# First attention of a hybrid block: scores two steps behind the projection, division through logarithm and exponential

### What is the reference?

```python
x = x + attn_a(layernorm(x)); x = x + ffn(layernorm(x))
x = x + attn_b(layernorm(x)); x = x + ffn(layernorm(x))

def attn_a(x):                      # x: 4 x 1024 x 256, 16 heads of 16
    q, k = elu(x @ Wq.T + bq) + 1, elu(x @ Wk.T + bk) + 1
    v = x @ Wv.T + bv
    numerator = einsum('bhtd,bhtde->bhte', q, cumsum(einsum('bhtd,bhte->bhtde', k, v), axis=2))
    denominator = einsum('bhtd,bhtd->bht', q, cumsum(k, axis=2))
    out = numerator / maximum(denominator, 1e-6)[..., None]
    return out @ Wo.T + bo
```

### What was edited?

A lag LM is put in between: GpSimd makes `qm` two steps behind the normalisation, and the scores and all that follows come one step later, so that the pipeline has 38 steps. `phi` and `vz` have four buffers in place of two. The order on each engine is changed. The division moves to the step after the sums: VectorE bounds the denominators, ScalarE takes `exp(-ln(den))` with one table loaded by hand, VectorE corrects this with one Newton step (two products) and multiplies by the sums. TensorE makes the values right behind the projection, and the output projection and logits between the two halves of the scores. The routing's placement (18 instructions) comes in one step in place of two. Core of the diff:

```diff
-    LX, LA, LB, LC, LD, LE = 0, 1, 2, 3, 4, 5
+    LX, LA, LM, LB, LC, LD, LE = 0, 1, 2, 3, 4, 5, 6
...
-        phi = B.sb("a_phi", [P, 2, 4, P])
+        phi = B.sb("a_phi", [P, 4, 4, P])
...
-        vz = B.sb("a_vz", [P, 2, 2 * PR, 80])
+        vz = B.sb("a_vz", [P, 4, 2 * PR, 80])
...
+                    if live(LX):
+                        i = it
+                        at_least(pool, ln_chain, 3 * i + 3)
+                        pool.tensor_tensor(rstd[:, par:par + 1], mv[:, par, 1:2], core.minus_half[:, :], ALU.pow).then_inc(ln_rstd, 1)
                     if live(LC):
                         i, q = it - LC, (par + LC) % 2
...
                         at_least(pool, x_chain, 4 * i + 4)
                         pool.tensor_tensor(rstd2[:, q:q + 1], mv2[:, q, 1:2], core.minus_half[:, :], ALU.pow).then_inc(r_rstd, 1)
-                    if live(LX):
-                        i = it
-                        at_least(pool, ln_chain, 3 * i + 3)
-                        pool.tensor_tensor(rstd[:, par:par + 1], mv[:, par, 1:2], core.minus_half[:, :], ALU.pow).then_inc(ln_rstd, 1)
-                    if live(LA):
...
+                    if live(LM):
+                        i, q = it - LM, (par + LM) % 2
                         at_least(pool, phi_ready, i + 1)
                         at_least(pool, s_psum, 8 * (i - 1))
                         for half in range(2):
...
+                act.add_instruction(mybir.InstLoadActFuncSet(name=nc.get_next_instruction_name(), engine=mybir.EngineType.Activation, act_func_set_id=6))
...
+                    if live(LC):
+                        i = it - LC
+                        act.wait_ge(o_chain, 3 * i + 1)
+                        act.activation(ln[:, :], den[:, :], ACT.Ln).then_inc(ln_ready, 1)
+                        act.wait_ge(ln_ready, i + 1)
+                        at_least(act, o_ready, i)
+                        act.activation(rec[:, :], ln[:, :], ACT.Exp, scale=-1.0).then_inc(seed_ready, 1)
...
-                    at_least(pe, s_ready, 2 * min(max(it - LB, 0), NT) if isinstance(it, int) else 2 * (it - LB))
-                    at_least(pe, v_ready, min(it - LA, NT) if isinstance(it, int) else it - LA)
-                    if live(LC):
-                        i, q = it - LC, (par + LC) % 2
...
-                        for k in range(KD):
-                            ins = pe.matmul(b_y, oT[:, q, k, :], wo[:, k, :], start=(k == 0), stop=(k == KD - 1))
-                        ins.then_inc(y_psum, 1)
-                    if live(LE):
-                        i = it - LE
...
-                        for k in range(KD):
-                            ins = pe.matmul(b_logits, xrT[:, k, :], rw[:, k, :], start=(k == 0), stop=(k == KD - 1))
-                        ins.then_inc(logits_psum, 1)
+                    at_least(pe, s_ready, 2 * min(it - LB, NT))
+                    at_least(pe, x_chain, 4 * min(it - 1 - LC, NT - 1) + 1)
+                    at_least(pe, logits_read, it - LE)
+                    if u == (DONE + 3) % GT and live(LE + GT + 2):
+                        routing.wait_counts_taken(pe, turn - 1 - (DONE + 3) // GT)
...
                         i, q = it - LB, (par + LB) % 2
                         at_least(pe, qm_ready, i + 1)
-                        scores(i, q, 0)
+                        scores(q, (u - LB) % 4, 0)
...
+                        if live(LB):
+                            at_least(pe, s_ready, 2 * (it - LB) + 1)
+                        at_least(pe, v_ready, i)
+                        for k in range(KD):
+                            ins = pe.matmul(b_v, turned[:, par, 0, k, :], wv[:, k, :], start=(k == 0), stop=(k == KD - 1))
+                        ins.then_inc(v_psum, 1)
...
-                            carried(u, q)
+                            carried((u - LB) % 4)
...
-                        if live(LC):
-                            at_least(pe, x_chain, 4 * (it - LC) + 1)
-                        if live(LE):
-                            at_least(pe, logits_read, it - LE + 1)
+                        at_least(pe, v_ready, min(it - LA + 1, NT))
+                    if live(LC):
+                        i, q = it - LC, (par + LC) % 2
+                        at_least(pe, o_ready, i + 1)
+                        for k in range(KD):
+                            ins = pe.matmul(b_y, oT[:, q, k, :], wo[:, k, :], start=(k == 0), stop=(k == KD - 1))
+                        ins.then_inc(y_psum, 1)
+                    if live(LE):
+                        i = it - LE
+                        at_least(pe, xrT_ready, i + 1)
...
-                            routing.wait_counts_taken(pe, turn - 1)
-                        scores(i, q, 1)
+                            routing.count(pe, turn - 1, b_counts)
+                        for k in range(KD):
+                            ins = pe.matmul(b_logits, xrT[:, k, :], rw[:, k, :], start=(k == 0), stop=(k == KD - 1))
+                        ins.then_inc(logits_psum, 1)
+                    if live(LB):
+                        i, q = it - LB, (par + LB) % 2
+                        scores(q, (u - LB) % 4, 1)
...
-                    if live(LA):
...
-                        for k in range(KD):
-                            ins = pe.matmul(b_v, turned[:, par, 0, k, :], wv[:, k, :], start=(k == 0), stop=(k == KD - 1))
-                        ins.then_inc(v_psum, 1)
...
-                        routing.vector(dve, turn - 1, routing.PLACE[k - 4])
-                    if u == DONE + 3 and k < 10 and live(LE + GT + 2):
-                        routing.vector(dve, turn - 1, routing.PLACE[8 + k])
+                        for n in routing.PLACE[18 * (k - 4) // 8:18 * (k - 3) // 8]:
+                            routing.vector(dve, turn - 1, n)
...
+                    if live(LC):
+                        i, q = it - LC, (par + LC) % 2
+                        dve.wait_ge(o_psum, i + 1)
+                        at_least(dve, seed_ready, i)
+                        dve.tensor_scalar(den[:, :], b_o[:, 256:512], DEN_EPS, None, ALU.max).then_inc(o_chain, 1)
+                    route(1, u, turn, live)
                     if live(LB):
                         mask(it - LB, 0)
-                    route(1, u, turn, live)
                     if live(LC):
                         i, q = it - LC, (par + LC) % 2
+                        dve.wait_ge(seed_ready, i + 1)
+                        dve.tensor_tensor(off[:, :], den[:, :], rec[:, :], ALU.mult).then_inc(o_chain, 1)
+                        dve.wait_ge(o_chain, 3 * i + 2)
+                        dve.scalar_tensor_tensor(off[:, :], off[:, :], -2.0, rec[:, :], ALU.add, ALU.mult).then_inc(o_chain, 1)
+                        dve.wait_ge(o_chain, 3 * i + 3)
+                        at_least(dve, y_psum, i - 1)
+                        dve.scalar_tensor_tensor(oT[:, q, :, :].rearrange("p k t -> p (k t)"), b_o[:, 0:256], -1.0, off[:, :],
+                                                 ALU.mult, ALU.mult).then_inc(o_ready, 1)
+                    route(2, u, turn, live)
...
+                        variance(x[:, it, :], stats[:, par, :], mv[:, par, :], ln_chain, 3 * it)
...
+                    if live(LC):
+                        i = it - LC
                         dve.tensor_tensor(x[:, i, :], x[:, i, :], bias_o[:, :], ALU.add).then_inc(biased, 1)
...
-                        dve.wait_ge(y_psum, i + 1)
-                        at_least(dve, biased, i + 1)
+                    if live(LA):
+                        i, q = it - LA, (par + LA) % 2
+                        at_least(dve, v_psum, i + 1)
...
+                        dve.tensor_tensor(vz[:, (u - LA) % 4, :, 0:64].rearrange("p a (c e) -> p a c e", c=4)[:, :, 0:4:3, :],
...
+                    if live(LX):
...
+                        dve.tensor_scalar(xln[:, par, :], x[:, it, :], mv[:, par, 0:1], rstd[:, par:par + 1],
...
+                    if live(LC):
+                        dve.wait_ge(y_psum, it - LC + 1)
+                    if live(LE):
+                        dve.wait_ge(logits_psum, it - LE + 1)
+                    if live(LB):
+                        mask(it - LB, 1)
+                    if live(LC):
...
                         dve.tensor_tensor(x[:, i, :], x[:, i, :], b_y, ALU.add).then_inc(x_chain, 1)
-                    route(2, u, turn, live)
                     if live(LE):
...
+                    route(4, u, turn, live)
                     if live(LC):
                         i, q = it - LC, (par + LC) % 2
-                        at_least(dve, x_chain, 4 * i + 1)
+                        dve.wait_ge(x_chain, 4 * i + 1)
...
-                    if live(LX):
...
-                        variance(x[:, it, :], stats[:, par, :], mv[:, par, :], ln_chain, 3 * it)
...
-                    if live(LB):
-                        mask(it - LB, 1)
...
+                    if live(LA):
+                        i, q = it - LA, (par + LA) % 2
```

(131 more changed lines are left out.)

### What did one profiled run look like?

The page is one execution under the profiler, slowest core; times in us unless marked ns, Lnnn a source line. Parts: engine busy times, 40 slices in busy tenths (PEclk is TensorE's granted clock), DMA queues, the critical chain, the costliest instruction groups (busy, mean ns, idle before and its releaser), DMA issues. The chain is left out here.

```text
span 2177.5 us, 48133 instructions
## 1 busy us (share of the span) xinstructions
PE 1883.8 (87%) x19420; PEld 1677.5 (77%) x19420; DVE 1182.5 (54%) x2980; ACT 775.0 (36%) x1337; POOL 844.5 (39%) x670
## 2 busy tenths in 40 slices
PE   5888888629999999948989988988882899999998
PEld 4666666529999999945866866865762899999998
DVE  4777877725455444515466566566462444455443
ACT  2222222114555444412331332332230544555443
POOL 1212333455555666521101221221303465555564
PEclk9999999959999999977997998998995899999999
DMA  9500010133445544350000000000101444444442
GB/s 367 211 11 22 31 36 32 49 136 90 124 116 131 131 130 108 79 133 30 3 2 20 22 21 20 22 21 20 42 11 49 147 116 107 125 111 131 131 118 25
DMA packets 108536, 175.70 MB, mean 81 GB/s; under 512 B 13777, under 2 KB 89041, under 8 KB 106321
## 3 DMA queue, kind: packets, MB, share of 16 engines
q1 hardware_dynamic: 79184, 135.32, 18.4%
q0 software_dynamic: 29184, 38.03, 9.3%
HBM read 104.31 MB, written 69.01 MB: 80 GB/s over the span
## 5 line engine op out<-in xcount | busy, mean ns | idle before, releaser
L990 ACT ACTIVATE f_e_h<-psum,expert_b 128x640 f32<-128x640 f32 x128 | 101.9, 796 | 226.6 <-PE psum L945 226.6
L990 ACT ACTIVATE g_e_h<-psum,expert_b 128x640 f32<-128x640 f32 x128 | 101.9, 796 | 226.6 <-PE psum L945 226.6
L960 PE MATMUL psum<-g_e_w_high,g_e_hT_low 128*128 128x256 f32 x640 | 179.1, 280 | 0.0
L959 PE MATMUL psum<-g_e_w_low,g_e_hT_high 128*128 128x256 f32 x640 | 179.1, 280 | 0.0
L958 PE MATMUL psum<-g_e_w_high,g_e_hT_high 128*128 128x256 f32 x640 | 179.1, 280 | 0.0
L960 PE MATMUL psum<-f_e_w_high,f_e_hT_low 128*128 128x256 f32 x640 | 179.1, 280 | 0.0
L959 PE MATMUL psum<-f_e_w_low,f_e_hT_high 128*128 128x256 f32 x640 | 179.1, 280 | 0.0
L958 PE MATMUL psum<-f_e_w_high,f_e_hT_high 128*128 128x256 f32 x640 | 179.1, 280 | 0.0
L943 PE MATMUL psum<-g_e_tokT_high,g_e_w_high 128*128 128x320 f32 x512 | 163.4, 319 | 1.5 <-issue 1.5
L943 PE MATMUL psum<-f_e_tokT_high,f_e_w_high 128*128 128x320 f32 x512 | 163.1, 319 | 1.5 <-DVE f_e_tokT_low L1021 1.5
L944 PE MATMUL psum<-g_e_tokT_low,g_e_w_high 128*128 128x320 f32 x512 | 159.4, 311 | 0.0
(11 more groups left out here) (283 smaller groups left out, 5174.9 us busy)
## 6 DMA issues: line engine op xcount, KB each, us to landing
expert_w<-in_w SPq DMA_DIRECT2D x64, 1024.0 KB, 8.1
slots_dram<-a_zero SPq DMA_DIRECT2D x2, 10400.0 KB, 46.2
f_e_tok<-slots_dram SPq DMA_DIRECT2D x16, 650.0 KB, 9.2
g_e_tok<-slots_dram SPq DMA_DIRECT2D x16, 650.0 KB, 9.5
x_tokens_a<-in_x SPq DMA_DIRECT2D x4, 1024.0 KB, 10.7
x_middle<-x_tokens_a SPq DMA_DIRECT2D x8, 512.0 KB, 3.2
x_tokens_b<-x_middle SPq DMA_DIRECT2D x4, 1024.0 KB, 9.8
out<-x_tokens_b SPq DMA_DIRECT2D x8, 512.0 KB, 2.9
```

The costliest lines, as they stand in the source:

```text
L959: pe.matmul(out, high, w2_low[:, v, c, :], start=False, stop=False)
L960: ins = pe.matmul(out, low, w2_high[:, v, c, :], start=False, stop=(c == KF - 1))
L990: act.activation(h[:, c % RING, :].rearrange("p (a b) -> p a b", a=2), psum[:, 2 * (c % 2):2 * (c % 2) + 2, 0:HALF], ACT.Gelu, bias=b1b[:, ...
```

### How long did it take before?

| what | before |
|---|---|
| three runs, us | 2178.73, 2181.8, 2184.09 (median 2181.8) |
| profiled execution: its own time, us | 2179.42 |
| profiled execution: span, us | 2177.5 |
| busy over the span: PE / VectorE / ScalarE / GpSimd | 87% / 54% / 36% / 39% |
| granted TensorE clock, mean over the span | 0.924 |
| busy from 100 to 150 us (first attention): PE / VectorE / ScalarE / GpSimd, us of 50 | 42.5 / 38.4 / 13.8 / 10.5 |
| first and last `a_oT` (one each tile), start, us | 37.3 and 424.8 |

### Faster or slower?

Run time went up by 1.5%.

| what | before | after |
|---|---|---|
| median of the runs, us (lowest to highest) | 2182.95 (2178.73 to 2184.24) | 2213.47 (2206.88 to 2223.27) |
| ratio, 95% interval | | 1.0147 (1.0104 to 1.0189) |
| span of the profiled execution, us | 2177.5 | 2209.0 |
| first and last `a_oT`, us | 37.3 and 424.8 | 38.2 and 449.4 |
| busy from 100 to 150 us: PE / VectorE / ScalarE / GpSimd, us of 50 | 42.5 / 38.4 / 13.8 / 10.5 | 41.2 / 33.4 / 15.9 / 12.9 |

The change makes the kernel slower by 1.5%. VectorE has less to do, as it was meant to, and the stage is longer. From the first `a_oT` to the last there are 31 steps: they took 387.6 us and take 411.2. The stage's start is 1.0 us later, its tail (last `a_oT` to ScalarE's first work on the experts' weights) 1.4 longer, 45.6 to 47.0. The other 5.5 us of the 31.5 by which the span grew lie in the unchanged stages behind it.

The account below looks back on a forecast made before the run. A ring through GpSimd was to bound the step at 11.4 to 11.5 us, as now; 6 us of routing hidden and about 5 for the 38th step gave 2180 us, range 2150 to 2200.

Parts of the forecast that it names:

- the chain that sets the step: Attention step, second mask through GpSimd's rstd and `qm`, scores, values and projection to the next second mask: 11.4 to 11.5 us.
- the second rstd: GpSimd's reciprocal standard deviation behind the variance after the residual, taken as 0.55 us in every step.
- VectorE's shorter work: Reciprocal out, some product work in: 0.9 us less a step, about 30 us in all if the ring stayed the same.
- the 38th step: The attention pipeline's added step, put at a cost of about 5 us.
- the routing: Routing instructions falling into VectorE's wait for the scores are hidden: about 2 us for each of three groups, 6 in all.
- the sum: One attention step: 5.2 us from second to first mask, 3.9 through the values, 2.3 to the next second mask.
- The prediction's way to slower: Each hop between engines in the longer ring costs 0.1 us more, half a microsecond a step: 2196 us.

### Why was the prediction wrong?

The forecast was 2180 us, no change, with a range to 2200 and a chance of 0.27 for slower; the kernel took 2213.47, 31 more than before.

**The main cause: the new order puts GpSimd's masked features on the chain that sets the step.** GpSimd makes them (`qm`) only behind the second rstd of a step, a reciprocal standard deviation that waits for the variance of the sum with the residual, and the next scores wait for them; TensorE waits 54.9 us for them over 31 steps. Made ahead of that rstd, with all else as changed, they bring the time from 2213 to 2169 us, below the kernel before (2186 beside it). The prediction had this chain right, and in kind also what it does: VectorE's shorter work buys nothing in a step without routing. With the reciprocal put back on VectorE such a step took 12.1 to 12.2 us at full clock, with the logarithm and exponential 11.9 to 12.2; the kernel took 12 us more, from steps with much routing (0.9 to 1.0 us) and, as far as the traces tell, a lower clock.

The 31.5 us by which the profiled span grew, beside what the forecast gave to each part:

| part | forecast, us | measured, us |
|---|---|---|
| nineteen of the 31 steps, without routing | 0 | +10.9 (226.7 to 237.6) |
| twelve steps, four to each group's routing | -6 | +12.7 (160.9 to 173.7) |
| start and tail of the stage, the 38th step | +5 | +2.4 |
| unchanged stages behind it | 0 | +5.5 |

The twelve are those over which the old order spreads the routing; the new one uses three of each four. Two terms of the forecast failed: the second rstd, which lies in every step, and the routing. Of the 10.9 us, 4.0 lie in the last two steps, where the granted clock was 0.62 and 0.63 (1.00 before). With `qm` early the nineteen steps took 210.1 us and the twelve 161.3, so the order on GpSimd weighs on both.

**The term that was mis-sized: the second rstd, 0.55 us in the sum, 0.97 measured.** The sum along the new chain gave a step of 11.4 to 11.5 us, "what a step takes now" (11.56 measured before); it was 11.9 to 12.2 at full clock. The 0.55 was read where the rstd ran beside VectorE's small variance operations. In the new order VectorE's features `phi`, with both inputs in SBUF, start 0.12 us ahead of the rstd, and the rstd ends 0.4 us after them; in the step with the placement, where `phi` comes 1.1 us later than the rstd, it took 0.57. With the router's normalised tile `xr` put ahead of `phi`, so that VectorE idles meanwhile, the rstd took 0.55, a step 11.5 to 11.8, near the sum, and the kernel 2195 us: 18 of the 31 us, part of it by a higher clock. The nineteen steps then took 222.1 us, less than before the change, and the twelve still 171.0. The prediction's way to slower (hops between engines of 0.1 us more each, 2196 us) had about that size and another reason. The Trainium skill, "SBUF — State Buffer", section "Who interferes with whom", says that a VectorE instruction with two SBUF inputs contends with a GpSimd instruction that reads SBUF, that the lock on the ports they share is exclusive, and that issue order decides who blocks. The trace agrees: the rstd took 0.97 us behind `phi`, 0.55 with VectorE idle.

**That routing on VectorE would hide in the wait for the scores, 6 us in all, failed.** No row stood behind the 6 us, and the twelve steps grew by 12.7. The step with the placement has all of its 18 instructions, and VectorE works 12.9 us in it against 8.5 in a step without routing; part of the routing stands ahead of the rstd (2.38 us from the residual instead of 1.36), part ahead of the first mask, which begins 6.96 us behind its scores instead of 0.83. It took 19.8 us where a turn of VectorE's loop follows, with 3.15 us without work (part of the 6.96), and 16.65 where none does. With VectorE's steps written out the gap was gone and the two steps of 19.8 us took 16.0. In the old order no such gap is seen: a wait for the scores stands at the two turns (2.77 and 2.60 us; 2.60 and 2.08 in the steps behind them). With the steps written out the kernel took only 2.6 us less; TensorE's clock was lower, and the gap's own share of the loss is not settled. Whether the placement in one step instead of two costs time was not tried.

**TensorE's clock was not in the sum.** Six steps without routing that ran in part at the lower level (1.2 GHz; granted clock 0.89 to 0.93) took 13.0 to 13.3 us, where those at the upper took 11.9 to 12.2; four at 0.94 to 0.95 took 11.9 to 12.0 all the same. The mean granted clock over the 31 steps fell from 0.952 to 0.917. In the old kernel 8 of the 31 steps lay below full clock (13.16 us for most of those without routing, against 11.56), in the changed one 22. With `qm` early the mean was 0.945 and with `xr` first 0.952, so part of what those two runs gave back is the clock's; how much was not separated.

**The 38th step** was put at 5 us; the stage's start and tail together grew by 2.4.

### What carries over to other kernels?

Work that leaves the busiest engine is worth only what the ring of waits lets through: follow one step along its releasers in the new order before counting the saving, and look at what the in-order engine beside it (here GpSimd) must finish first. An operation that another engine's next step waits for belongs ahead of one that waits for late data, if its own inputs are long there. A duration read from one place in a step holds only for the neighbours it had there.

### What did the runs show of the hardware?

In these runs GpSimd and VectorE lengthened each other, both ways: the 128x1 rstd took 0.55 us with VectorE idle and 0.97 behind `phi` (128x512, two inputs); VectorE's `xr` (128x256) 0.41 alone and 0.69 when it started 0.06 us behind `qm`; `phi` 0.69 alone and 1.10 beside `qm`. A turn of VectorE's loop left 2.9 to 3.2 us without work in the changed kernel and in the three experiments that kept the loop; with the steps written out no such gap is seen.
